# Row maxima of an edge softmax: half of the units get their penalties from TensorE, and VectorE reduces them plainly

### Which function is being tuned?

```python
src = jnp.concatenate([src0, dst0, loop])
dst = jnp.concatenate([dst0, src0, loop])
xt = x @ W
s_node = xt @ a_src
d_node = xt @ a_dst
e_all = jnp.concatenate([e_contrib, e_contrib, jnp.zeros((num_nodes,), xt.dtype)])
logits = leaky_relu(s_node[src] + d_node[dst] + e_all, NEG_SLOPE) / T
m = segment_max(logits, dst, num_segments=num_nodes)
```

### What was edited?

For list 1 TensorE first writes minus the penalties into the bank, by one matmul of 512 columns whose weights are minus the identity, and then adds the spread scores to it by the 4 matmuls of before. TensorE now waits for the penalties of list 1. VectorE takes the maximum of such a bank by `tensor_reduce`, which has one input and no second output. List 0 is handled as before. ScalarE makes the negative identity once.

```diff
+        minus = sb("minus", [P, P], BF16)
...
+                nc.scalar.activation(minus[:, :], K.identb[:, :], ACT.Copy, scale=-1.0).then_inc(s_far.sem, 1)
...
             def _(pe):
                 wait(pe, s_pick, 6)
+                wait(pe, s_far, 2)
...
                     for k in range(2):
+                        if k == 1:
+                            wait(pe, s_pen, 2 * q + 2)
                         for v in range(QUAD):
                             wait(pe, s_max, q * 2 * QUAD + k * QUAD + v - QUAD + 1)
+                            if k == 1:
+                                nc.tensor.matmul(wide[v][:, :, :].rearrange("p r e -> p (r e)"), minus[:, :], pen[k][:, u % 2, v, :], start=True, stop=False)
                             for r in range(SLOTS):
-                                m = nc.tensor.matmul(wide[v][:, r, :], pick[:, (k * QUAD + v) * SLOTS + r, :], gT[:, u % 2, :], start=True, stop=True)
+                                m = nc.tensor.matmul(wide[v][:, r, :], pick[:, (k * QUAD + v) * SLOTS + r, :], gT[:, u % 2, :],
+                                                     start=k == 0, stop=k == 0 or r == SLOTS - 1)
                             m.then_inc(s_w.sem, 1)
...
                     for k in range(2):
-                        wait(dve, s_pen, 2 * q + k + 1)
+                        if k == 0:
+                            wait(dve, s_pen, 2 * q + 1)
                         for v in range(QUAD):
                             e = k * QUAD + v
                             wait(dve, s_w, q * 2 * QUAD + e + 1)
                             wait(dve, s_max, q * 2 * QUAD + e - 1)
                             dve.nop(nofuse=True)
+                            if k == 1:
+                                nc.vector.tensor_reduce(gm[:, w, e:e + 1], wide[v][:, :, :].rearrange("p r e -> p (r e)"), AX.X, ALU.max).then_inc(s_max.sem, 1)
+                                continue
                             nc.vector.tensor_tensor_reduce(out=junk[:, e % 2, :], in0=wide[v][:, :, :].rearrange("p r e -> p (r e)"),
                                                            in1=pen[k][:, w, v, :], scale=1.0, scalar=-FAR, op0=ALU.subtract, op1=ALU.max,
                                                            accum_out=gm[:, w, e:e + 1]).then_inc(s_max.sem, 1)
```

More of the change, by code:

```diff
@@ L2059, in _ @@
             def _(act):
+                nc.scalar.activation(minus[:, :], K.identb[:, :], ACT.Copy, scale=-1.0).then_inc(s_far.sem, 1)
                 nc.scalar.activation(far[:, :], K.iotac[:, :], ACT.Copy, scale=-FAR).then_inc(s_far.sem, 1)
-                wait(act, s_far, 1)
+                wait(act, s_far, 2)
                 def keep(i, u):
@@ L2146, in attention_maxima @@
             finished(*[(s, 8 * NQs) for s in s_key[k]], *[(s, (QUAD if k == 0 else 1) * 8 * NQs) for s in s_in[k]])
-        finished((s_pick, 6), (s_far, 1), (s_g, NQs), (s_kept, NQs), (s_gp, NQs), (s_t, NQs), (s_tc, NQs), (s_pen, 2 * NQs),
+        finished((s_pick, 6), (s_far, 2), (s_g, NQs), (s_kept, NQs), (s_gp, NQs), (s_t, NQs), (s_tc, NQs), (s_pen, 2 * NQs),
                  (s_w, 2 * D.NG), (s_max, 2 * D.NG), (s_top, 2 * D.NG), (s_r, 3 * NQs))
```

### What does the profiler show before the change?

One profiled execution on the slowest core, in us unless ns is written; L12 is line 12 of the kernel. 1 busy time (PEld: TensorE's weight loads), 2 busy tenths in 40 slices (PEclk: granted clock), 3 DMA queues, 4 the chain that ended last, 5 costly groups with the idle time before them and its releaser, 6 DMA issues. The chain is left out here.

```text
span 18433.6 us, 333194 instructions
## 1 busy us (share of the span) xinstructions
PE 11152.1 (60%) x72558; PEld 8523.8 (46%) x72559; DVE 10301.3 (56%) x36116; ACT 4431.9 (24%) x11901; POOL 9070.6 (49%) x10038
## 2 busy tenths in 40 slices
PE   6555555555553666666597466564456776667886
PEld 5333333333332555555486344442234665336776
DVE  9555555555552233333485577675246555877776
ACT  0111111111110122222211244002520112556665
POOL 0466666656563455555676344554620345553332
PEclk9666776676665666666555556776555555557888
DMA  9522222222223222222431599775664677885554
GB/s 376 222 62 65 65 64 66 62 65 62 65 62 71 50 58 59 59 58 58 74 68 42 118 308 306 233 223 167 206 201 120 218 240 233 265 267 183 180 176 144
DMA packets 2144345, 2589.93 MB, mean 141 GB/s; under 512 B 892241, under 2 KB 1761818, under 8 KB 2144194
## 3 DMA queue, kind: packets, MB, share of 16 engines
q1 hardware_dynamic: 1749158, 1741.66, 32.4%
q0 software_dynamic: 353792, 655.17, 11.2%
q10 hardware_dynamic: 41244, 191.56, 2.7%
HBM read 1738.44 MB, written 848.86 MB: 140 GB/s over the span
## 5 line engine op out<-in xcount | busy, mean ns | idle before, releaser
L566 POOL DMA_INDIRECT edges_by_dst<-rec,pos x1568 | 1541.6, 983 | 2026.5 <-DVE rec L501 1530.2
L989 POOL DMA_INDIRECT sc_rows<-src_table,sc_idx x1664 | 1585.8, 953 | 1411.5 <-DVE sc_tp L1087 747.9
L566 POOL DMA_INDIRECT edges_by_cell<-rec,pos x1568 | 1554.7, 992 | 524.7 <-issue 521.3
L1757 PE MATMUL ex_rows<-table,ex_oh 128*128 x6528 | 1138.5, 346 | 983.3 <-DVE ex_stage L1733 316.9
L1039 PE MATMUL sc_loc<-dst_table,sc_ohT 128*128 x3328 | 760.3, 400 | 1090.0 <-ACT sc_ohT L1005 1000.0
L1757 PEld LDWEIGHTS ex_rows<-table,ex_oh 128*128 128x128 bf16 x6528 | 761.9, 132 | 1359.6 <-issue 1317.2
L2253 PE MATMUL at_part<-cell_edge_term,key_in_block 128*66 128x128 f32 x8704 | 1180.0, 297 | 244.0 <-issue 193.0
L1845 PE MATMUL gs_part<-gs_rows,gs_oh 128*128 128x192 bf16 x6528 | 1008.0, 317 | 516.6 <-issue 205.9
L1098 DVE TENSOR_TENSOR sc_qk<-sc_loc,sc_kv 128x256 f32<-128x256 f32 x416 | 176.6, 424 | 1923.0 <-ACT sc_kv L1018 1376.8
L530 DVE SCALAR_TENSOR_TENSOR junk<-rowb,keycol,earlier 128x128 f32<-128x128 f32 (+1 forms) x3136 | 1148.3, 413 | 158.8 <-issue 155.6
L2253 PEld LDWEIGHTS at_part<-cell_edge_term,key_in_block 128*66 128x66 f32 x8704 | 1086.5, 153 | 319.0 <-issue 308.5
(11 more groups left out here) (402 smaller groups left out, 26520.5 us busy)
## 6 DMA issues: line engine op xcount, KB each, us to landing
ex_keys<-src_key_rows SPq DMA_DIRECT2D x1632, 128.0 KB
gs_rows<-dst_rows_by_src SPq DMA_DIRECT2D x1088, 192.0 KB
rowb<-sort_key_rows SPq DMA_DIRECT2D x392, 512.0 KB
ex_keys<-dst_key_rows SPq DMA_DIRECT2D x1088, 128.0 KB
dst_rows_by_src<-patY ACTq DMA_DIRECT2D x1, 104448.0 KB
rows_by_src<-ex_stage SPq DMA_DIRECT2D x544, 192.0 KB
scored_dst_rows_by_src<-patZ ACTq DMA_DIRECT2D x1, 71808.0 KB
scored_rows_by_src<-ex_stage SPq DMA_DIRECT2D x544, 132.0 KB
```

The lines of the kernel that those rows point to most:

```text
L566: nc.gpsimd.indirect_dma_start(out=out, out_offset=bass.IndirectOffsetOnAxis(ap=pos[:, u, k, j:j + 1], axis=0), in_=row, in_offset=None).t ...
L989: nc.gpsimd.indirect_dma_start(out=rows[:, u, j, :], out_offset=None, in_=tabS, in_offset=bass.IndirectOffsetOnAxis(ap=idx[:, u, j:j + 1], ...
L1757: m = nc.tensor.matmul(rows[k][u % deep][r // 2][:, r % 2, 0:W], oh[k][:, u % deep, r * P:(r + 1) * P], t3[:, bass.ds(held[k][u], 1), :].r ...
```

### How long did it take before?

| what | value |
|---|---|
| time, median of 3 (lowest to highest) | 18482.83 us (18454.21 to 18484.58) |
| the profiled execution: its time, its span | 18435.32 us, 18433.6 us |
| the function's matmuls, first and last start | 15593.3 us, 16676.6 us of the span |
| VectorE busy, whole span | 10301.3 us (56%) |
| TensorE busy, whole span | 11152.1 us (60%) |
| granted TensorE clock from 15597 to 16679 us | 0.50 of full speed |

### What happened to the run time?

Change in run time: +0.26%.

| | before | changed |
|---|---|---|
| time, median (lowest to highest), 25 and 24 runs side by side | 18454.21 us (18422.41 to 18491.92) | 18507.97 us (18458.01 to 18553.40) |
| the profiled execution's span | 18433.6 us | 18473.1 us |
| ratio of the times, 95% interval | | 1.0026 (1.0018 to 1.0034) |

The changed kernel is slower: the medians are 54 us apart, and by the ratio of the runs side by side it is 0.26%.

The account below looks back on a forecast made before the run. VectorE was taken to set the stage's pace; its 0 to 5 us gain and TensorE's late fourth bank, 20 to 40 us, summed to +20 to +40 us (about zero at 2.4 GHz): 18,505 us likeliest, range 18,468 to 18,560.

Parts of the forecast that it names:

- VectorE's gain: On VectorE, taking the penalties from half of the maxima leaves plain maxima 0.60 to 0.61 us apart, gaining 0 to 5 us.
- The rival way to a faster kernel: VectorE's plain reduce advances every 0.53 us with TensorE's clock risen, saving 44 us, 18,440 us; chance of faster 0.12.
- TensorE's time: TensorE's list 1 units take 0.85 us each with the added matmul; the fourth is ready 4.4 us after the first maximum.
- the term for the start of list 1: TensorE starts list 1 0.82 us after the turn's first maximum: 0.69 until the first bank is free, 0.14 to start.
- the lateness of the fourth bank: List 1's fourth bank reaches VectorE 0.15 to 0.3 us late each turn, 20 to 40 us over 136 turns.
- the likeliest case: Whole kernel: 18,505 us likeliest, +22 us over the kernel before, within a sum of +20 to +40 us.
- the top of the sum: Whole kernel: upper end of the summed effect, +20 to +40 us at the 1.2 GHz clock.
- Within 0.2%: Whole kernel: time stays within 0.2% of the kernel before, chance 0.50.
- slower: Whole kernel: the changed kernel takes longer than the one before, outside the within-0.2% case, chance 0.38.
- The clock: TensorE's clock stays at 0.50 (1.2 GHz), +20 to +40 us; about zero if longer matmul runs bring 2.4 GHz.

### Why was the prediction right, and where its sizes were not?

**What happened.** The change added a matmul of 512 columns to each of TensorE's units of list 1. The units then take 0.85 us each, VectorE takes one every 0.60 us, and the lead of four banks is used up by the fourth: the turn's eighth maximum starts 1.10 us after the seventh instead of 0.61 us, 66 us over 136 turns, of which 8 us come back at the ends of turns. The stage grew by 58 us, the timed kernel by 54 us. Of the 66 us, 26 us are TensorE's time for the added columns and 40 us are signals from TensorE that reached VectorE late. That the cause is the late bank and not the work itself is shown by one run: with the same instructions, but list 1 ahead of list 0 in each turn, VectorE's waits for banks fell from 58 us to 2 us and the kernel ran at 0.9983 (0.9972 to 0.9995) of the time before, against 1.0026 for the change.

**VectorE's gain was called 0 to 5 us: right.** The prediction read from a plain copy, which records the same 0.69 us and lets its successor start after the same 0.61 us, that a second input and the accumulator's read cost nothing. With the plain maxima alone, penalties left out, the maxima started 0.60 us apart, about 5 us in all, and the timed ratio was 0.9995 (0.9984 to 1.0006). The rival way to a faster kernel, one plain maximum every 0.53 us and 44 us saved, fell with it.

**TensorE's time was right to 0.1 us.** The forecast had the fourth unit ready 4.4 us after the turn's first maximum, at 0.85 us a unit; the recorded ends say 4.31 us on average, and 4.35 us in a turn at the lower clock. Most of the difference is in the term for the start of list 1, put at 0.82 us. It was read from a maximum at 16213.57 that the rows call the start of a turn, but that is the turn's second one; the first starts at 16212.96, and TensorE's weight load follows it by 0.75 us. VectorE loads its block numbers once in four turns and pauses for it. In the first two turns after such a pause the wait is the forecast one: the eighth maximum comes 0.82 and 0.79 us after the seventh, 0.2 us late.

**The step that was mis-sized is the lateness of the fourth bank**, put at 0.15 to 0.3 us a turn, 20 to 40 us in all. It measured 0.485 us on average, 66 us in all, since in 51 of the 68 third and fourth turns TensorE's signal reached VectorE late by more than a quarter of a microsecond, mostly by 0.65 or 1.35 us (on average the eighth maximum starts 1.35 and 1.49 us after the seventh there). Had all turns been like the first two, the term would be (0.805 - 0.611) x 136 = 26 us; the late signals make up the other 40 us of 66. TensorE isn't later in those turns: its fourth unit ends 4.33 and 4.31 us after the first maximum there, against 4.34 us in the first turns. That the late signals are a thing of their own is shown by a run in which the added matmul had 384 columns instead of 512: the first turn lost its wait altogether (0.60 us), the third and fourth kept 1.14 and 1.37 us, and the kernel still took 1.0021 of the time before. With GpSimd's indirect loads cut to one of four, the eighth maximum started at most 0.85 us after the seventh, the stage fell from 1139.1 to 1087.3 us, 6 us over the kernel before, and the time was 1.0005 (0.9993 to 1.0018) of the kernel before on that chip. With SyncE's loads of the edges' keys cut to 1/16 the stage was 1121.2 us, and with none of them 1135.0 us.

**Why the time was met all the same.** The forecast of 18,505 us was reckoned from a kernel before of 18,483 us; in the runs made side by side that kernel took 18,454 us. An effect of +54 us where +22 us was the likeliest case and +40 us the top of the sum lands at 18,508 us. The direction and the mechanism were right. The size was not: the effect was more than twice the likeliest one, and the time was met by luck, because the kernel before ran 29 us below the value that the forecast started from. "Within 0.2%", given the highest chance (0.50), was not what happened; slower, at 0.38, was.

**The clock** was forecast to stay at its lower level or to make the loss vanish at the upper one. It did something between: 0.63 on average in place of 0.50. But from a turn's first added matmul to the end of the fourth unit it was 0.52, and 0.73 in the rest of the turn, so the upper level was mostly granted where VectorE didn't wait for TensorE. The added matmul averaged 617 ns, against 0.63 us in a turn at the lower level (0.50, 1.2 GHz).

**What stays open.** How the indirect loads hold up TensorE's signals isn't shown, nor whether it is GpSimd's issuing or the packets of the loads. The schedule matters as well: with list 1 first, and all indirect loads in place, ScalarE's copies of TensorE's transposes started at most 0.13 us after the recorded end for all 136 of them. The Trainium skill (Perfetto Trace Analysis, Per-engine timelines) says that the recorded end of a matmul is an estimate, and that its signal goes out once PSUM has acknowledged the data and must then spread. By that, either the writes themselves or the signals behind them may have been late; no run here tells these apart. In favour of the signals is that, in a turn where VectorE started 0.79 us after the recorded end of its bank's matmuls, the matmuls behind them kept their pace of 0.107 us. Nor is it shown why the first turn after VectorE's pause is always on time.

### What carries over to other kernels?

- Work that is moved to an engine with idle time must fit the lead of the buffers between the two, stretch by stretch, not on average: here TensorE's matmuls had waited 401 us for VectorE in the stage, and still they came late in 131 of 136 turns because the dear units stood where the lead was shortest. Put them where the consumer has something else to do.
- Before a consumer's instruction is made simpler, look at how far apart its successors start. If a plain copy of the same size has the same distance, as 0.61 us here for 512 elements, a second input less gains next to nothing (0.60 us here).
- A lead of a few tenths of a microsecond behind TensorE isn't safe where GpSimd issues indirect loads: here its signals came 0.65 or 1.35 us late in most third and fourth turns. Whether they do in another kernel is read from the time between a matmul's recorded end and its reader's start.

### What did the runs show of the hardware that was not expected?

- TensorE's signals reached VectorE and ScalarE late together, mostly by 0.65 or 1.35 us. VectorE's eighth maximum started more than 0.4 us after the recorded end of its matmuls in 54 of 136 turns, with GpSimd issuing four indirect loads a turn (0.96 us each). With one a turn it started at most 0.14 us after that end in every turn in which VectorE had waited for the bank. The amount of DMA traffic by itself didn't bring it: at a DMA share of 0.43, without key loads, delays of up to 1.4 us remained; at 0.65, with few indirect loads, none did. Four indirect loads a turn by themselves didn't bring it either: with list 1 first no copy of a transpose was late.
- The kernel before had late signals too, without a loss: its transposes' copies on ScalarE start 0.12 us after the transpose's recorded end in every first and second turn of four, but 0.3 to 1.1 us in 28 of the 33 copies made in third ones. VectorE lost nothing by it.
- A plain maximum over 512 values of PSUM, one with a second input and an accumulator, and a copy of the same size record 0.68 to 0.69 us each.
